# Third layer of a four-layer stack: the mixing two batches behind the attention, in banks of its own

### What does this kernel compute?

```python
# x: (8, 256, 256); ctx serves as keys and values
gate_input = concatenate([q, k, v], axis=-1)
igate, fgate = gate_input @ ig_kernel + ig_bias, gate_input @ fg_kernel + fg_bias
cums = cumsum(log_sigmoid(fgate))                     # over tokens
log_D = where(tril, cums_s - cums_t, -inf) + igate_t
D = exp(log_D - max(log_D))
C = (q @ k.T) / sqrt(64) * D
h = (C / (maximum(abs(C.sum(-1)), exp(-max_log_D)) + 1e-6)) @ v
x = x + headnorm(h) * outnorm_weight                  # q = layernorm(x)

y = layernorm(x); y_prev = y moved on by one token    # the mixing
r = sigmoid((mu_r * y + (1 - mu_r) * y_prev) @ W_r.T)
k = square(relu((mu_k * y + (1 - mu_k) * y_prev) @ W_k.T))
x = x + r * (k @ W_v.T)
```

### What was edited?

The mixing moves from one batch behind the attention to two: its normalisation, transpose and mix (`turn_f`, `mix`) run one iteration behind, and its three projections two behind, so the loops run to B + 2 instead of B + 1. The projections write to `ps_x` (k), `ps_s[0]` (r) and `ps_s[1]` (v) instead of `ps_s[0]`, `ps_s[1]` and `ps_q[0]`. `project_k` takes the eight matmuls of the gates of the batch to come, two behind each of its own four, and the projections are spread over the iteration. The mixing's normalisation goes from VectorE to GpSimd, and that of the first two batches of the attention from GpSimd to VectorE. The centring of the values goes through two banks instead of four, and that of batches 5 to 7 moves into iteration 0. The arithmetic is the same. The diff, cut to its core:

```diff
-            def f_root(b):
+            def f_normalize(b):
                 pool.wait_ge(f_var_ready, b + 1)
                 pool.tensor_tensor(f_rstd[:, b, :], f_var_eps[:, b, :], G.mhalf(TPB), ALU.pow).then_inc(f_rstd_ready, 1)
+                pool.wait_ge(f_rstd_ready, b + 1)
+                after(pool, fT_done, b)
+                for i in range(TPB):
+                    ins = pool.tensor_scalar(fxn[:, i, :], X[:, TPB * b + i, :], f_moments[:, b, i, 0:1],
+                                             f_rstd[:, b, i:i + 1], ALU.subtract, ALU.mult)
+                ins.then_inc(fxn_ready, 1)
...
-            normalize(0)
-            normalize(1)
-            for w_ in range(B + LAG):
-                if w_ >= LAG:
-                    f_root(w_ - LAG)
+            for b in range(2):
+                root_of(b)
+            for w_ in range(B + 2):
+                if 0 < w_ <= B:
+                    f_normalize(w_ - 1)
                 if w_ + 2 < B:
                     normalize(w_ + 2)
                 if w_ < B:
                     finish(w_)
-                if w_ >= LAG:
-                    f_add(w_ - LAG)
+                if w_ >= 2:
+                    f_add(w_ - 2)
...
             act.wait_ge(laid, 1)
             values_in(0)
+            x_turned(0)
             values_in(1)
-            x_turned(0)
             values_in(2)
+            softened(0)
             values_in(3)
-            softened(0)
-            for b in range(4, B):
-                values_in(b)
+            values_in(4)
             x_turned(1)
-            for w_ in range(B + LAG):
+            for w_ in range(B + 2):
                 now, more = w_ < B, w_ + 1 < B
                 if now:
-                    for n in range(HEADS):
-                        decays(w_, n)
+                    decays(w_, 0)
+                    decays(w_, 1)
+                if w_ == 0:
+                    for b in range(5, B):
+                        values_in(b)
+                if w_ >= 2:
+                    squared_relu(w_ - 2)
+                if now:
+                    decays(w_, 2)
+                    decays(w_, 3)
                     least(w_)
-                if w_ >= LAG:
-                    f_turned(w_ - LAG)
                 if more:
                     softened(w_ + 1)
+                if w_ >= 2:
+                    receptance(w_ - 2)
                 if now:
                     squares(w_)
-                if w_ >= LAG:
-                    squared_relu(w_ - LAG)
-                    receptance(w_ - LAG)
+                if 0 < w_ <= B:
+                    f_turned(w_ - 1)
...
+            def normalize(b):
+                vector.wait_ge(rstd_ready, b + 1)
+                for i in range(TPB):
+                    ins = vector.tensor_scalar(xn[:, b % 2, i, :], X[:, TPB * b + i, :], moments[:, b, i, 0:1],
+                                               rstd[:, b, i:i + 1], ALU.subtract, ALU.mult)
+                ins.then_inc(first_ready, 1)
...
             mean_and_var(0)
+            vector.wait_ge(G.landed["mlstm"], 16 * 3)
+            vector.tensor_tensor(gates_w[:, 1, :, :], gates_w[:, 1, :, :], gates_w[:, 2, :, :], ALU.add).then_inc(gates_summed, 1)
             vector.memset(fT[:, :, 0:1], 0.0)
             vector.memset(zeros[:, :], 0.0)
             vector.memset(vaug[:, :, :, DH:VW], 1.0)
+            normalize(0)
+            vector.memset(g[:, :, :, :], 0.0).then_inc(laid, 1)
+            mean_and_var(1)
             vector.tensor_copy(ident_b[:, :], G.const("ident"))
-            vector.tensor_scalar(beyond[:, :], G.const("upto"), -BEYOND, BEYOND, ALU.mult, ALU.add)
-            vector.memset(g[:, :, :, :], 0.0).then_inc(laid, 1)
-            vector.wait_ge(G.landed["mlstm"], 16 * 3)
-            vector.tensor_tensor(gates_w[:, 1, :, :], gates_w[:, 1, :, :], gates_w[:, 2, :, :], ALU.add).then_inc(gates_summed, 1)
-            vector.wait_ge(laid, 1)
-            mean_and_var(1)
+            vector.tensor_scalar(beyond[:, :], G.const("upto"), -BEYOND, BEYOND, ALU.mult, ALU.add).then_inc(laid, 1)
+            vector.wait_ge(laid, 2)
+            normalize(1)
             gates_in(0)
             log_forget(0)
             gains(0)
             maxima(0)
             tops(0)
             vector.wait_ge(w_in, 16 * 4)
-            for w_ in range(B + LAG):
+            for w_ in range(B + 2):
                 now, more = w_ < B, w_ + 1 < B
-                if w_ >= LAG:
-                    f_mean_and_var(w_ - LAG)
                 if now:
                     weigh(w_, 0)
                     weigh(w_, 1)
-                if w_ >= LAG:
-                    f_normalize(w_ - LAG)
+                if 0 < w_ <= B:
+                    f_mean_and_var(w_ - 1)
                 if more:
                     gates_in(w_ + 1)
                 if w_ + 2 < B:
...
                 if now:
                     weigh(w_, 2)
                     weigh(w_, 3)
-                if w_ >= LAG:
-                    mix(w_ - LAG, 1, k_mixed)
                 if more:
                     log_forget(w_ + 1)
-                if w_ >= LAG:
-                    mix(w_ - LAG, 0, r_mixed)
-                if more:
                     gains(w_ + 1)
                 if now:
                     norms(w_)
                 if more:
                     maxima(w_ + 1)
+                if w_ >= 2:
+                    outputs(w_ - 2)
                 if now:
                     scale(w_)
                 if more:
                     tops(w_ + 1)
-                if w_ >= LAG:
-                    outputs(w_ - LAG)
+                if 0 < w_ <= B:
+                    mix(w_ - 1, 1, k_mixed)
+                    mix(w_ - 1, 0, r_mixed)
...
-            def gates(b):
+            def gate(b, n):
+                k, at = divmod(n, 2 * DC)
+                i, c = ((1, 0), (1, 1), (0, 0), (0, 1))[at]
+                source = ctxT[:, b, c, :] if i else xnT[:, b % 2, c, :]
+                return pe.matmul(ps_g[:, 2 * HEADS * k:2 * HEADS * (k + 1)], source[:, k * P:(k + 1) * P], gates_w[:, i, c, :],
+                                 start=at == 0, stop=at == 2 * DC - 1)
+
+            def await_gates(b):
                 pe.wait_ge(xnT_ready, b + 1)
                 pe.wait_ge(ctx_in[b], 16)
                 after(pe, top_ready, b)
-                for k in range(TPB):
-                    for i, source in enumerate((xnT[:, b % 2, :, :], ctxT[:, b, :, :])):
-                        for c in range(DC):
-                            ins = pe.matmul(ps_g[:, 2 * HEADS * k:2 * HEADS * (k + 1)], source[:, c, k * P:(k + 1) * P],
-                                            gates_w[:, i, c, :], start=i == 0 and c == 0, stop=i == 1 and c == DC - 1)
+
+            def gates(b):
+                await_gates(b)
+                for n in range(2 * TPB * DC):
+                    ins = gate(b, n)
                 ins.then_inc(gates_done, 1)
...
             def turn_f(b):
                 pe.wait_ge(fxn_ready, b + 1)
-                pe.wait_ge(xnT_ready, min(b + 2 + LAG, B))
+                pe.wait_ge(xnT_ready, min(b + 3, B))
                 after(pe, fT_ready, b)
+                after(pe, relu_s, b)
                 turn(fxn).then_inc(fT_done, 1)
 
-            def project_k(b):
+            def project_k(b, beside):
                 pe.wait_ge(k_mixed, b + 1)
-                pe.wait_ge(decay_ready, HEADS * min(b + 1 + LAG, B))
-                after(pe, relu_s, b)
-                for m in range(DC):
-                    for c in range(DC):
-                        ins = pe.matmul(ps_s[0][:, m * S:(m + 1) * S], w[:, 1, c, m * P:(m + 1) * P], mixed[:, 1, c, :],
-                                        start=c == 0, stop=c == DC - 1)
-                ins.then_inc(k_done, 1)
+                pe.wait_ge(xnT_ready, min(b + 4, B))
+                pe.wait_ge(fT_ready, b + 1)
+                if beside:
+                    await_gates(beside)
+                for n in range(DC * DC):
+                    m, c = divmod(n, DC)
+                    ins = pe.matmul(ps_x[:, m * S:(m + 1) * S], w[:, 1, c, m * P:(m + 1) * P], mixed[:, 1, c, :],
+                                    start=c == 0, stop=c == DC - 1)
+                    if n == DC * DC - 1:
+                        ins.then_inc(k_done, 1)
+                    if beside:
+                        gate(beside, 2 * n)
+                        ins = gate(beside, 2 * n + 1)
+                if beside:
+                    ins.then_inc(gates_done, 1)
...
             def project_r(b):
                 pe.wait_ge(r_mixed, b + 1)
+                pe.wait_ge(decay_ready, HEADS * min(b + 3, B))
                 after(pe, recep_ready, b)
-                project(ps_s[1], mixed[:, 0, :, :], 0).then_inc(r_done, 1)
+                project(ps_s[0], mixed[:, 0, :, :], 0).then_inc(r_done, 1)
 
             def project_v(b):
                 pe.wait_ge(act_ready, b + 1)
```

(101 more changed lines are left out.)

### Where does the old version spend its time?

The page is one execution under the profiler, slowest core; times in us unless marked ns, Lnnn a source line. Parts: engine busy times, 40 slices in busy tenths (PEclk is TensorE's granted clock), DMA queues, the critical chain, the costliest instruction groups (busy, mean ns, idle before and its releaser), DMA issues. The chain is left out here.

```text
span 1610.0 us, 30533 instructions
## 1 busy us (share of the span) xinstructions
PE 1323.2 (82%) x9980; PEld 1067.4 (66%) x9980; DVE 795.5 (49%) x2559; ACT 484.6 (30%) x1096; POOL 464.9 (29%) x461
## 2 busy tenths in 40 slices
PE   5988899958888887888961999986788888899991
PEld 4766788945555556877860788864555656788881
DVE  6786334445667644333544245543555655333333
ACT  3554011115455430110100434432545443111010
POOL 1245422231333325223124134332122433211110
PEclk9999899979999989999985667787999999999996
DMA  9001343221013005544532000000000201333216
GB/s 302 1 28 39 124 144 118 73 76 28 33 34 120 28 15 186 174 125 132 164 103 69 18 0 1 1 1 20 15 8 22 100 28 38 114 122 122 82 43 219
DMA packets 87010, 123.58 MB, mean 77 GB/s; under 512 B 11536, under 2 KB 61456, under 8 KB 86640
## 3 DMA queue, kind: packets, MB, share of 16 engines
q1 hardware_dynamic: 49728, 56.10, 11.2%
q10 hardware_dynamic: 25824, 34.10, 6.8%
q0 software_dynamic: 11344, 31.92, 5.5%
HBM read 83.96 MB, written 38.13 MB: 76 GB/s over the span
## 5 line engine op out<-in xcount | busy, mean ns | idle before, releaser
L1304 PEld LDWEIGHTS bank<-f_xT,f_up 128*128 128x128 f32 x2144 | 260.3, 195 | 8.4 <-DVE f_xT L1186 3.2
L1304 PE MATMUL bank<-f_xT,f_up 128*128 128x128 f32 x2144 | 261.6, 278 | 2.1 <-DVE f_xT L1186 2.1
L375 DVE TENSOR_REDUCE mha_nmax<-bank 128x2 f32<-128x512 f32 x256 | 170.0, 686 | 158.0 <-PE bank L496 116.7
L1313 PE MATMUL bank<-f_down,f_hT 128*128 128x256 f32 x832 | 200.7, 384 | 15.1 <-DVE f_hT L1220 15.1
L496 PE MATMUL bank<-l_took,mha_q 32*128 32x256 f32 x1024 | 151.6, 414 | 61.3 <-DVE mha_nmax L375 45.7
L281 ACT ACTIVATE l_took<-bank 128x512 f32<-128x512 f32 x256 | 139.3, 598 | 156.4 <-PE bank L504 138.2
L1313 PEld LDWEIGHTS bank<-f_down,f_hT 128*128 128x128 f32 x832 | 150.6, 191 | 38.5 <-issue 21.3
L496 PEld LDWEIGHTS bank<-l_took,mha_q 32*128 32x128 f32 x1024 | 91.7, 190 | 102.5 <-DVE mha_nmax L375 64.6
L504 PE MATMUL bank<-l_took 32*128 32x256 f32 x1024 | 150.1, 411 | 2.2 <-DVE l_took L384 2.0
L1067 POOL DMA_INDIRECT yout<-f_y,f_to x66 | 63.5, 962 | 285.9 <-DVE f_y L1244 163.9
L1118 ACT ACTIVATE f_hT<-bank,f_b 128x128 f32<-128x128 f32 x148 | 46.3, 364 | 313.7 <-PE bank L1304 313.7
(11 more groups left out here) (286 smaller groups left out, 2392.7 us busy)
## 6 DMA issues: line engine op xcount, KB each, us to landing
f_up<-in_W ACTq DMA_DIRECT2D x26, 512.0 KB, 4.8
f_xt<-rows SPq DMA_DIRECT2D x88, 132.0 KB, 2.1
f_down<-in_W ACTq DMA_DIRECT2D x20, 512.0 KB, 5.2
f_xt<-rows SPq DMA_DIRECT2D x20, 264.0 KB, 2.7
ring<-yout SPq DMA_DIRECT2D x8, 512.0 KB, 4.0
mha_ctxT<-in_ctxT SPq DMA_DIRECT2D x16, 256.0 KB, 2.8
l_took<-yout SPq DMA_DIRECT2D x16, 256.0 KB, 5.4
f_up<-in_W SPq DMA_DIRECT2D x6, 512.0 KB
```

Of the source, the lines that this page charges most:

```text
L375: vector.tensor_reduce(nmax[:, p, :, at], ps_s[n % 2][:, :].rearrange("p (k s) -> p k s", s=S), AX.X, ALU.min).then_inc(max_ready, 1)
L1304: ins = pe.matmul(into, up[q][i][:, c, m * P:(m + 1) * P], xT[:, c, :], start=c == 0, stop=c == DC - 1)
L1313: ins = pe.matmul(ps_y[:, 0:D], hT[:, m, :], down[q][:, m, :], start=m == 0, stop=m == HC - 1)
```

### What were the times without the change?

| | |
|---|---|
| time, median of 3 (lowest to highest) | 1619.26 us (1615.59 to 1622.8) |
| the profiled execution, and its span | 1611.62 us, 1610.0 us |
| TensorE matmuls busy over the span | 1323.2 us (82%) |
| VectorE / ScalarE / GpSimd busy | 795.5 / 484.6 / 464.9 us |
| mean granted TensorE clock | 0.9 of full |
| first instructions of the third layer | 876.8 us |
| first `spread` of iterations 0, 1, 2, 3 | 896.75, 919.67, 946.84, 970.61 us |
| last addition of the third layer | 1098.73 us, 1.26 us long |

### Did it help?

Slower: a run takes 0.79% more time than it did.

| | before | changed |
|---|---|---|
| median (lowest to highest), 16 runs each | 1622.18 us (1615.59 to 1625.58) | 1634.9 us (1621.82 to 1652.02) |
| ratio | 1 | 1.0079, 95% interval 1.0057 to 1.0101 |
| profiled execution, span | 1611.62, 1610.0 us | 1636.85, 1635.2 us |
| third layer, first transfer to that of the next layer | 876.81 to 1101.20: 224.4 us | 881.46 to 1120.80: 239.3 us |
| rest of the span | 1385.6 us | 1395.9 us |

The change made the kernel slower by 0.8%, 12.7 us between the medians. In the profiled executions the third layer alone is 14.9 us longer. The rest, unchanged code, differs by 10.3 us between these two executions; over the traces of the changed kernel and the five experiments it lies between 1387.8 and 1399.9 us, and the profiled execution of before was itself a quick one, 10.6 us under its median. So the rest is scatter, and no reason is sought there.

What follows compares the result with a forecast made beforehand. TensorE sets the third layer's pace: 24 us saved over five iterations, 3 at the start, 5 less and 3 more in the first two, 5 more at the end, giving 24; counting on 16 gave 1603 us, range 1590 to 1619.

Steps and rivals of the forecast that it cites:

- What sets the pace, and where the clock falls before: Third layer's loop: TensorE busy nearly throughout 23.8 us, 13.9 at clock 0.51, falling behind the gates' narrow matmuls.
- An iteration takes 19 us if the clock holds, with 2 us of new waits: Loop iteration: 13.9 us at low clock shrink to about 7, giving about 17; new waits add 2 us.
- The clock holds in most iterations; minus 16 us in all: Third layer: all terms would give 24 us, but the clock not holding in every iteration leaves 16 us, 1603 us.
- the strongest way to the other side: Iteration's end: clock falls, diluted projection does not restore it; iterations of 25 us, about 1628 us; slower given 0.13.
- The extra iteration costs 5 us at the end: Layer's end: about 5 us more, with GpSimd's normalisation of 2.43 us on the closing chain.
- fill idle time for free: Layer's end: work of batch 6 partly fills the 5.24 us in which TensorE idles.
- VectorE's first normalisation starts the loop 3 us sooner: Start of the third layer: the first normalisation, done by VectorE, starts the loop about 3 us sooner.
- Iterations 0 and 1, minus 2 us together: First two loop iterations: the second loses its projections, 5 us less; the first takes up three centrings, 3 us more.

Runs made afterwards that it cites:

- the five experiments: Changed kernel with unread matmuls in waits, 1612.7 us; matmuls mid-iteration, 1627.92; gates in one block, 1614.17; block and matmuls in waits, 1608.6; block and closing operations on VectorE, 1610.87.

### Why was the prediction wrong?

The prediction was 1603 us, and the kernel came to 1634.9.

**The cause.** Most of the miss is the granted TensorE clock in the loop. In the profiled executions the layer is 14.9 us longer, where 16 us less was forecast. Of these 30.9 us the five full iterations make 22.6 (6.6 us more instead of 16 less), the start 5.1 and the end 4.7, and iterations 0 and 1 give 1.5 back. Within the change it is the gates' narrow matmuls, placed between those of a projection, that make the clock costly. With the gates put back in one block ahead of the projection, and all else as changed, the kernel took 1614.2 us instead of 1634.9, 0.5% less than the kernel before instead of 0.8% more.

Two things work together. The clock falls in or right behind two waits at the end of an iteration, 0.73 us for the row maxima and 0.87 us for the copy between the two transposes, though not each time: with two useless matmuls put into each of them the clock stayed at 1.00 in iterations 3 to 6, of which the first three took 19.2 to 19.3 us, and the kernel 1612.7 us. With four such matmuls in the middle of the iteration instead, it still fell, and the kernel took 1627.9 us. And once it is low, the projection with 8-column matmuls between its own does not bring it back. Four such projections began at low clock with nothing put behind them (three in the changed kernel, one in the kernel with matmuls in the waits); it was still low when each ended, and came back about 10 to 18 us later, in one of the other projections. Of five undiluted ones that began at low clock in iterations 2 to 6, in the kernels with the gates in a block, four had it back within about 1 us of their end, the fifth about 9 us later. So the two low stretches that began within the loop of the changed kernel last 29.6 and 21.4 us, where one lasted 13.9 us before and 10 with the gates in a block. Where the clock falls varies, which fits the scatter of 23 us between executions of the changed kernel (six with matmuls in the waits lay within 6.9 us); that link is argued, since each kernel has one trace.

Set against the kernel before, and not against the forecast, the end of the layer costs more than the loop: 9.7 us against 6.6.

**Point by point.** *What sets the pace, and where the clock falls before:* right. TensorE was busy nearly throughout, and more than half of each iteration (13.9 of 23.8 us) ran at half speed.

*An iteration takes 19 us if the clock holds, with 2 us of new waits:* right, 19.9 and 19.3 us (iterations 4 and 5). The waits came to 2.8 and 2.1 us: 0.73 and 0.87 in each, and 1.20 and 0.53 for the mixing.

*The clock holds in most iterations; minus 16 us in all:* this step failed. The clock no longer fell at the gates, but it held in two of five: iteration 2 began at the low clock of iteration 1, and 3 and 6 at a fall in the waits at the end of the iteration before. The diluted projection brought it back in none of the three, and iterations 2 to 6 together took 6.6 us more than before instead of 16 less. The case against it was named, as the strongest way to the other side, with 1628 us, and being slower at all was given 0.13: the clock falls where waits and narrow matmuls stand close together, and the diluted projection does not restore it. That is what happened, and it cost more than that case allowed.

*The extra iteration costs 5 us at the end:* too small, it cost 9.7. From the first `spread` of the last batch to the next layer it was 35.1 us, then 44.8. Up to the norms of the last batch 3.9 us were added (14.8 against 10.9), by two projections of an older batch and 2.04 us of waiting for the mixing. From there to the moments of the mixing's normalisation 2.4 us were added (9.6 against 7.2): VectorE mixes the older batch first, for 4.57 us, and begins the moments 2.0 us after GpSimd's addition that they need. From those to the transpose 3.4 us were added (6.2 against 2.9): GpSimd normalises in 2.43 us, and the transpose then waits behind the older batch's projections, which begin at low clock. From the transpose to the layer's last addition both take 13.0 us. So batch 6 did not fill idle time for free, as forecast: it stood in front, and TensorE idled 14.2 us of the stretch, where it idled 13.0 before. The timeline of the changed kernel there:

```profile
1077.02 1.72 POOL L1897 TENSOR_TENSOR l_h<-l_h,kept_out_gain 128x512 f32<-128x512 f32 x1 [0.87 <-DVE l_h L2113]
1077.64 4.58 DVE L2124 SCALAR_TENSOR_TENSOR l_mixed<-l_step_x,l_mu,l_fT 128x256 f32<-128x256 f32 x4
1078.81 1.33 POOL L1901 TENSOR_TENSOR X<-X,l_h 128x512 f32<-128x512 f32 x1
1080.10 1.44 POOL L1906 TENSOR_TENSOR X<-X,l_out 128x512 f32<-128x512 f32 x1
...
1098.75 3.78 PE L2303 MATMUL bank<-l_mixed,l_w 128*128 128x256 f32 x8 [5.76 <-DVE l_mixed L2124]
...
1102.53 2.43 POOL L1888 TENSOR_SCALAR l_fxn<-X,l_f_moments,l_f_rstd 128x256 f32<-128x256 f32 x2
...
1106.63 0.60 PE L2202 MATMUL bank<-consts,l_fxn 128*128 128x128 f32 x4
```

The four mixing operations took 1.67 us before, when GpSimd was idle beside them; now they meet its multiplication and two additions and take 4.58 us. With two of these three moved from GpSimd to VectorE, each mixing operation took 0.48 us again, but the kernel was no faster than without that move (0.3% under the kernel before, against 0.5%, with intervals that overlap).

*VectorE's first normalisation starts the loop 3 us sooner:* wrong, the loop starts 2.1 us later (22.0 us after the layer's first transfer, 19.9 before). The gates of batch 0 do start sooner, 3.8 us behind the start of the first centring instead of 7.6. But the centrings of batches 1 and 2 now run behind the gates instead of ahead of them, and ScalarE's copies of their results still stand ahead of its exponent and wait for them (the second is shown):

```profile
892.12 0.17 DVE L2049 SCALAR_TENSOR_TENSOR l_soft<-l_z 128x8 f32<-128x8 f32 x1
...
894.92 0.59 ACT L1929 COPY l_vaug<-bank 128x512 f32<-128x512 f32 x1 [1.12 <-PE bank L2195]
895.40 0.21 ACT L1938 ACTIVATE l_soft<-l_soft 128x8 f32<-128x8 f32 x1
```

The exponent's input is there at 892.29 us and it runs at 895.40, so of the 3.8 us gained 3.1 are lost. Two more centrings, of 2.05 and 1.86 us, then stand ahead of TensorE's turns of the gates and of the row maxima: from VectorE's forget gates to the first `spread` it takes 6.3 us, before 4.7. The last 1.1 us lie in the first transfer, after which the first centring starts 4.7 us into the layer, before 3.6. That is outside the change: in five other kernels with the same start it was 3.5 to 3.9 us.

*Iterations 0 and 1, minus 2 us together:* the sum is near, 3.5 us less, but by luck. Iteration 0 was to take 3 us more for its centrings and took 1.0 less, at a clock of 0.71 where it had 0.50 before. Iteration 1 was to take 5 us less without its projections and took 2.5 less, at 0.50 where it had 0.61 before.

### What carries over to other kernels?

Here, narrow matmuls mixed into wide ones did not average out for the clock. With the waits filled, the iteration that began at low clock took 28.3 us in the mixed form, and 24.0 with the narrow ones in a block. Nor was the mixed form better where the clock held: 19.2 and 17.8 us against 18.7 and 17.2. All that it saved was a dip of the clock behind the block, about 1 us in two of the four iterations that followed. If mixing is wanted, first remove what drops the clock, or leave one wide group undiluted to bring it back. A software pipeline one stage deeper has to be paid at its end, in the order of each engine's program and not in its idle time: add up which older work stands in front of the last batch on every engine. When work moves in time, look at what GpSimd does beside VectorE's two-input operations in its new place.

### What did the runs show of the hardware?

A busy TensorE can stay at 1.2 GHz for 29.6 us (29.58 of 29.60 us busy, clock 0.50), with transposes, matmuls of 4, 8 and 65 columns, some of 32 or 64 rows, and projections in it. The Trainium skill, "TensorE: Matmul & The Clock Gate", Part 1, says that the throttled state is the default and that activity releases it, with two levels. The traces agree on the two levels: transposes of one size take 0.64 or 1.08 us. They also show that a high busy share in the profile does not by itself come with full speed, and that short waits can matter: matmuls that did nothing useful, put into waits of under 0.9 us, made the kernel 1.4% faster than without them (1612.7 against 1634.9 us).

VectorE's `scalar_tensor_tensor` of 128x256 f32 with both tensors in SBUF took 0.48 us alone and 1.37 us (median) beside GpSimd's multiplication and additions, and GpSimd's multiplication took 1.72 us instead of 1.27. The Trainium skill, "SBUF — State Buffer", Who interferes with whom, says that a VectorE instruction with two SBUF inputs contends with a GpSimd instruction that reads SBUF; its section "Summary: rules for kernel authors" says that the second one to issue is blocked until the first has finished. The trace agrees for VectorE: GpSimd's three operations end at 1078.74, 1080.14 and 1081.54 us, and VectorE's four, of about 1.4, 1.4, 1.4 and 0.47 us from 1077.64 on, end a quarter of a microsecond behind each, the last alone.
